# The first cross product of a gated delta net head, ahead of half a transposed output

## The diff under test

In the loop step, which runs for the heads 1 to 14, TensorE does `cross(j, 4)` ahead of `turn_out(g, 1)` instead of behind it, and ScalarE does the two copies of `keep_X(j, 4)` ahead of `keep_out(g, 1)`. Nothing else is touched; the first and the last head have code of their own and stay as they are.

```diff
@@ TensorE, step(j) @@
                     if beside:
                         project(h, 3)
+                    cross(j, 4)
                     if tail:
                         turn_out(g, 1)
-                    cross(j, 4)
                     if beside:
                         project(h, 4)
                     grow(j, 4)
@@ ScalarE, step(j) @@
                     if beside:
                         tap(h, 3)
                         tanh(h, 2)
+                    keep_X(j, 4)
                     if tail:
                         keep_out(g, 1)
-                    keep_X(j, 4)
                     if beside:
                         tanh(h, 3)
                         tap(h, 4)
```

## The computation

```python
# 16 sequences of 64 tokens here; 16 key heads, 2 value heads for each; DK = DV = 128
mixed = silu(causal_conv4(x @ W_qkv.T))            # q, k, v
q = l2norm(q) * DK ** -0.5;  k = l2norm(k)
g = -exp(A_log) * softplus(a + dt_bias);  beta = sigmoid(b)
for t in range(S):                                  # the recurrence
    state = state * exp(g[t])
    delta = (v[t] - k[t] @ state) * beta[t]
    state = state + outer(k[t], delta)
    out[t] = q[t] @ state
o = out * rsqrt(mean(out ** 2) + EPS) * norm_w * silu(z)
x = x + o @ W_out.T
```

## Where the time went without the edit

| | before |
|---|---|
| median of three runs | 1641.95 us |
| the profiled execution: its span | 1645.7 us |
| TensorE busy (matmuls) | 1546.6 us, 94% |
| VectorE busy | 1102.0 us, 67% |
| ScalarE busy | 597.5 us, 36% |
| GpSimd busy | 599.3 us, 36% |
| a middle head, 902.54 to 954.07 us: length; TensorE, VectorE, ScalarE busy | 51.53; 50.61, 41.41, 23.48 us |
| the head 852.00 to 902.54 us: length; TensorE busy | 50.54; 50.32 us |
| granted TensorE clock in these two heads | 1.00 |
| one DMA into T, from issue to landing, shortest, median, longest | 1.6, 2.0, 3.3 us |

### Its profile

How to read it: one execution, slowest core, us unless ns; L and a number is a source line. 1 busy time by engine, 2 the same in 40 slices (tenths; PEclk the granted TensorE clock), 3 DMA queues, 4 the chain that set the end, 5 groups by cost and what they waited for, 6 DMA issues and landing times. The chain is left out here.

```text
span 1645.7 us, 34054 instructions
## 1 busy us (share of the span) xinstructions
PE 1546.6 (94%) x14224; PEld 1087.5 (66%) x14224; DVE 1102.0 (67%) x1726; ACT 597.5 (36%) x1044; POOL 599.3 (36%) x936
## 2 busy tenths in 40 slices
PE   7999789999988679999999999999999987999999
PEld 3444368877875557777777777777777775555556
DVE  4667486687567567877788877888878734543443
ACT  2323254345334343444444444444444521111110
POOL 1200133244234475554664546545466421000000
PEclk9999889999999789999999999999999997999999
DMA  7533300010000221212211122121221113100000
GB/s 216 155 94 98 77 1 2 27 27 1 1 1 7 68 43 42 46 34 56 50 50 38 46 43 51 44 42 34 56 50 50 24 27 131 82 1 0 13 1 13
DMA packets 150536, 75.76 MB, mean 46 GB/s; under 512 B 128304, under 2 KB 131632, under 8 KB 148592
## 3 DMA queue, kind: packets, MB, share of 16 engines
q1 hardware_dynamic: 150384, 73.60, 17.6%
HBM read 55.73 MB, written 17.83 MB: 45 GB/s over the span
## 5 line engine op out<-in xcount | busy, mean ns | idle before, releaser
L1900 DVE SCALAR_TENSOR_TENSOR W<-PS,wc,W 128x504 f32<-128x504 f32 x375 | 274.7, 733 | 88.7 <-ACT W L1580 79.8
L1580 ACT ACTIVATE W<-PS,wc 128x512 f32<-128x512 f32 x125 | 85.8, 686 | 170.7 <-PE PS L1275 116.6
L2240 PE MATMUL PS<-HT,wgu 128*128 128x512 f32 x320 | 143.5, 592 | 0.0
L1275 PE MATMUL PS<-HT,wv 128*128 128x512 f32 x252 | 125.1, 619 | 4.3 <-DVE W L1900 4.3
L1447 PE MATMUL PS<-wo,ogT 128*128 128x256 f32 x512 | 120.8, 395 | 7.6 <-DVE dl L1964 5.1
L1298 PE MATMUL PS<-wz,HT 128*128 128x256 f32 x512 | 123.4, 388 | 0.7 <-DMA wz<-in_gdn_w 0.7
L1275 PE MATMUL PS<-HT,wkq 128*128 128x512 f32 x248 | 119.2, 604 | 0.9 <-DVE W L1900 0.9
L2374 DVE SCALAR_TENSOR_TENSOR act<-th,PS 128x512 f32<-128x512 f32 x48 | 33.0, 687 | 128.2 <-ACT th L2300 128.2
L1447 PEld LDWEIGHTS PS<-wo,ogT 128*128 128x128 f32 x512 | 99.6, 197 | 24.3 <-DVE dl L1964 5.3
L1800 POOL TENSOR_TENSOR rr<-nm,con 128x8 f32<-128x8 f32 x16 | 26.5, 1659 | 236.0 <-DVE nm L1929 236.0
L1584 ACT ACTIVATE W<-W 128x512 f32<-128x512 f32 x125 | 78.2, 625 | 90.1 <-DVE W L1900 90.1
(11 more groups left out here) (285 smaller groups left out, 3152.8 us busy)
## 6 DMA issues: line engine op xcount, KB each, us to landing
a_rows<-AT SPq DMA_DIRECT2D x16, 512.0 KB, 2.6
wk<-in_l0x_k SPq DMA_DIRECT2D x16, 384.0 KB, 3.5
wgu<-in_moe_gu SPq DMA_DIRECT2D x5, 1024.0 KB, 14.9
queries_scratch<-tts SPq DMA_DIRECT2D x32, 128.0 KB, 2.7
wkq<-in_gdn_w SPq DMA_DIRECT2D x16, 256.0 KB, 2.8
wv<-in_gdn_w SPq DMA_DIRECT2D x16, 256.0 KB, 2.8
wz<-in_gdn_w SPq DMA_DIRECT2D x16, 256.0 KB, 3.2
wo<-in_gdn_w SPq DMA_DIRECT2D x16, 256.0 KB, 2.9
```

Of the source, the lines that this page charges most:

```text
L1275: mm = pe.matmul(PS[:, qbank(h, q), :], w[:, o:o + DK], HT[:, k, f * 512:(f + 1) * 512], start=(k == 0), stop=(k == DC - 1))
L1580: a.activation(acc[:, flows(h, q), :], PS[:, qbank(h, q), :], ACT.Copy, scale=wc[:, h % 2, 4 * c + 3:4 * c + 4]).then_inc(s["tap"], 1)
L1900: v.scalar_tensor_tensor(a0, p0, wc[:, h % 2, 4 * c + 2 - k:4 * c + 3 - k], a0, ALU.mult, ALU.add).then_inc(s["conv"], 1)
L2240: mm = pe.matmul(PS[:, 2 * (i % 2) + w, :], pack[:, k, w, :], HT[:, k, f * N:(f + 1) * N], start=(k == 0), stop=(k == DC - 1))
```

## A guess before measuring

The prediction took TensorE to bound the kernel where the change acts. Waits of 6.7 us less about 0.4 us left give about 6 us, less about 1 us for T leaves 5 us: 1637 us, range 1631 to 1645.

## On the chip

About level: a run takes 0.25% less time than it did.

| | before | after |
|---|---|---|
| median of 20 runs each, taken side by side | 1641.73 us | 1637.34 us |
| after / before, with 95% interval | | 0.9975 (0.9965 to 0.9986) |
| span of the profiled execution | 1645.7 us | 1636.0 us |
| TensorE / VectorE / ScalarE busy | 1546.6 / 1102.0 / 597.5 us | 1540.9 / 1098.6 / 597.3 us |
| output product of head 1 to that of head 14 (13 heads) | 646.69 to 1312.62: 665.93 us | 644.08 to 1304.01: 659.93 us |

The change made the kernel 0.25% faster, 4.4 us by the medians. The interval of the ratio leaves 2.3 to 5.7 us. The two profiled executions stand 9.7 us apart, more than the kernels do. The one of before is a long one: its span of 1645.7 us lies near the top of the twenty times of that kernel (1636.67 to 1646.38 us).

What follows compares the result with a forecast made beforehand.

Steps and rivals of the forecast that it cites:

- Who bounds: In the fourteen middle heads TensorE's matmuls run almost without a gap; the one repeated gap, before the first growing product, totals 6.7 us.
- The size of the gain at the gap: Before the first growing product, each of nine waits shrinks by up to 0.9 us: 6.7 less about 0.4, about 6 us.
- What T gives back: Before the cross product, now wanted at 869.93 while T's last transfer lands about 870.0: about 1 us lost over all heads.
- the later output copy: On ScalarE, the output copy moves to about 925.66 to 926.67, ahead of the scores at 928.60, and costs nothing.
- The way to the other side: T lands up to 1.3 us later in every head; fourteen waits of some 1 us, about 1650 us; slower by over 0.5%: 0.07.

## Looking back

### Why the prediction was right

The prediction was 1637 us with 1631 to 1645 us as the range, and the kernel took 1637.34 us. It forecast a gain of 5 us, and 4.4 us were measured.

**The main cause.** The kernel is 4.4 us faster because ScalarE now copies the first cross product with its masks ahead of an output copy of about 0.9 us that is not urgent. TensorE, on which everything hangs in these heads, stood for 6.7 us in nine of them before the growing product that needs the masked copies, and for 0.3 us in the trace after the change. With ScalarE's two copies moved and TensorE left as it was, the kernel took 1639.24 us beside 1643.37 us of the kernel before and 1639.77 us of the whole change; with TensorE's cross product moved alone it took 1645.67 us, level with the kernel before within its interval (ratio 1.0005, 0.9986 to 1.0023), and the waits stayed at 5.9 us.

**Who bounds.** The prediction said that TensorE bounds the heads and that its one repeated gap is the one before the growing product. That held: a head without that gap took 50.54 us before the change and 50.49 us after it.

**The size of the gain at the gap.** It said that each wait would shrink by up to 0.9 us, about 6 us in all. The two traces differ by 6.4 us there. Of this about 4.8 us are the new order, an estimate: in the trace after the change VectorE's first silus of the heads were held up by 6.1 us and not by 7.6 us as in the trace before, and under the old order that would have given waits of about 5.1 us instead of 6.7 us. So the size of this term is right in part because the execution of after was a milder one.

**What T gives back.** It took off 1 us because the cross product now wants T about when the last DMA lands. 0.8 us of such waits came, in two heads. They come with TensorE's half of the change (0.8 us in the trace with it alone, none with ScalarE's half alone), which buys nothing that was measured: the whole change took 1639.77 us and ScalarE's half alone 1639.24 us, level within the spread.

**The step that was missing.** It held that the later output copy costs nothing, and that is so (in the latest head after the change it ends 1.6 us before the scores begin), but it did not ask what stands next behind the gap. The scores need VectorE's last silu of the queries. The move makes that silu no earlier, so in the latest heads TensorE, now earlier, waits for it: 1.3 us in four heads after the change, none before. In a second trace of the same changed kernel, whose first silus were held by only 3.4 us in all, there was no such wait, so this term lies between 0 and 1.3 us. In the first pair of traces the sum is 6.4 - 0.8 - 1.3 = 4.3 us, where the prediction had 6 - 1 = 5 us. That both are near the measured 4.4 us (2.3 to 5.7 us by the interval) is in part luck: how late GpSimd is varies from execution to execution by more than the difference.

**The way to the other side** was that T would land late in every head and cost fourteen times 1 us. In two traces of the changed kernel it was late in two heads each, by 0.5 us at most, and with TensorE's half alone in one, by 0.8 us.

**What the prediction did not explain** is why some heads wait and others do not. In the trace before the change VectorE's first silu of a head is stretched from 0.68 us to as much as 2.09 us while GpSimd scales the gated output, and ends about 0.55 us behind it; all that follows on VectorE and ScalarE is late by the difference, up to the masked copies. With GpSimd's second scaling cut to one tile of eight (the other seven left unscaled), on the kernel before and with nothing moved, that silu never took over 0.70 us in these heads, the waits for the masked copies were 0.2 us (another 1.2 us of idling before the growing product, in two heads, has no known cause), and the kernel took 1637.79 us beside 1643.37 us. Why GpSimd starts its scaling later in one head than in the next was not found.

### What to carry to other kernels

When the bounding engine waits for a copy, look at the queue of the engine that makes the copy before looking at the producer: the input may have been ready long ago, with something that nobody waits for standing ahead in the queue. Moving the producer earlier does nothing then, and can expose the loads that feed it. Before the gain of a closed gap is written down in full, find the next thing the bounding engine needs from the same late chain: it limits what comes through. And when a gap is there in some rounds of a loop and not in others that run the same instructions, compare the two instruction by instruction for the one whose length differs; it leads to the cause. Last, before a difference of waits between two traces is put down to a change, a second trace of the same kernel shows how much they differ by themselves.

### What the runs showed of the hardware

- A `scalar_tensor_tensor` on VectorE with both tensors in SBUF (128x512, float32) took 0.68 us alone and up to 2.15 us when it started during a GpSimd `tensor_tensor` of 1.9 us over 128x1024, the longer the earlier it started in it. It ended 0.54 to 0.56 us behind GpSimd in the six cases read off (1.03, 1.50, 1.63, 1.73, 2.09 and 2.15 us long). The loss shows as a longer busy span of the VectorE instruction, not as idle time, so no list of waits names GpSimd for it.
- Which of the two pays goes by the order in which they start. The 28 scalings between 610 and 1280 us in the trace of before took 1.896 to 1.899 us each, so there only VectorE paid. With ScalarE's two copies moved alone, VectorE's silu twice ran in front of GpSimd's second scaling, and that scaling took 2.34 us; in the second trace of the changed kernel this happened once, with 2.45 us. VectorE came in between two scalings that followed each other directly: a silu that began during the first (at 1070.60 us) ended 0.55 us behind it and was 0.86 us long.
- Three heads in a row took exactly 50.54 us before the change and none of them waited (after it 50.49 or 50.50 us), so a difference of a few tenths in one head can be read from one trace, while whole runs of one kernel spread over 6.8 us and more.
